# Local attention in two halves of 64 queries by 128 keys, exponentials in place in PSUM, one normalising product per parity

### Which function is being tuned?

```python
def local_attention(q, k, v):                     # q, k already l2-normed, scaled, rotated
    b, h, n, d = q.shape
    w = n // WINDOW                               # WINDOW = 64
    bq = q.reshape(b, h, w, WINDOW, d) * QK_SCALE
    bk = k.reshape(b, h, w, WINDOW, d)
    bv = v.reshape(b, h, w, WINDOW, d)
    def look_around(t):
        p = jnp.pad(t, ((0, 0), (0, 0), (1, 0), (0, 0), (0, 0)))
        return jnp.concatenate([p[:, :, :w], p[:, :, 1:]], axis=3)
    bk, bv = (look_around(bk), look_around(bv))
    ...
    sim = jnp.einsum('bhwid,bhwjd->bhwij', bq, bk)
    mask = (i < j) | (i > j + WINDOW) | (j == -1)
    sim = jnp.where(mask, -jnp.finfo(sim.dtype).max, sim)
    attn = jax.nn.softmax(sim, axis=-1)
    out = jnp.einsum('bhwij,bhwjd->bhwid', attn, bv)
    return out.reshape(b, h, n, d)

# one layer
h = shift_token(x)
q, k, v = jnp.split(h @ wqkv, 3, axis=-1)
...
x = x + o @ wo
```

### What does the change do?

A tile's scores become two halves, each 64 queries by 128 keys for each head: rows 0 to 63 of a bank see keys 0 to 127 of the kept row, rows 64 to 127 see keys 64 to 191. All four heads of one parity fit in one bank (0 or 1). The exponentials are written over the scores in PSUM, and one VectorE product of 128x512 for each parity multiplies them by the inverse sums and writes them to SBUF. The probabilities are turned in two sets of four, both into bank 2, so the second waits until the first is copied. The turns of the next tile's keys and queries now stand between these two sets, keys first, and VectorE copies the queries ahead of the odd probabilities. The values are weighed in one pass of 64 tokens each, for which GpSimd keeps a second arrangement of the values (`vw`: previous half and first half), two copies of 64x512 in place of one of 64x256; the keys' window is kept in one copy of 128x256 in place of two of 64x256.

```diff
-KEYS = WIN + TILE
+KEYS = 2 * WIN
...
-        kT = sb("kT", [P, 2, H // 2, WIN + KEYS])
+        kT = sb("kT", [P, 2, H // 2, WIN + TILE])
         v2 = carve(6 * NE + 3 * H * WIN, 2, INNER)
 
 
-        vw = sb("vw", [WIN, 2, H // 2, DH])
+        vw = sb("vw", [P, 2, INNER])
         nmx = sb("nmx", [P, H])
 
 
-        pr = carve(6 * NE, H // 2, 2 * KEYS)
+        pr = carve(6 * NE, H, KEYS)
         rsum = sb("rsum", [P, H])
         rinv = sb("rinv", [P, H])
         pT = carve(3 * NE, H, TILE)
-        pTw = carve(4 * NE, H // 2, TILE)
         oT = carve(5 * NE + INNER, INNER // P, TILE)
...
-        def place(h):
-
-            return (h % 2) * (H // 2) + h // 2
-
-        def scores_of(h):
-            o = (place(h) // 2) * CH + (place(h) % 2) * KEYS
-            return PS[:, o:o + KEYS]
-
-        def keys_of(row, odd):
-
-            return row[:, 0:KEYS] if odd else row[:, WIN:WIN + KEYS]
+        def scores_of(j):
+
+            return bank(j).rearrange("p (g k) -> p g k", k=KEYS)
...
-                    nc.gpsimd.tensor_copy(kT[0:DH, 1 - u, :, KEYS:KEYS + WIN], kT[0:DH, u, :, TILE:KEYS])
-                    nc.gpsimd.tensor_copy(kT[DH:P, 1 - u, :, 0:WIN], kT[DH:P, u, :, TILE:KEYS]).then_inc(kw_ready, 1)
+                    nc.gpsimd.tensor_copy(kT[:, 1 - u, :, 0:WIN], kT[:, u, :, TILE:TILE + WIN]).then_inc(kw_ready, 1)
...
-                    even = v2[WIN:P, u, :].rearrange("p (g e d) -> p g e d", e=2, d=DH)[:, :, 0, :]
-                    nc.gpsimd.tensor_copy(vw[:, 1 - u, :, :], even).then_inc(vw_ready, 1)
+                    nc.gpsimd.tensor_copy(vw[WIN:P, u, :], v2[0:WIN, u, :]).then_inc(vw_ready, 1)
                     pool.wait_ge(vw_ready, t + (START + 1))
+                    plain(pool)
+                    nc.gpsimd.tensor_copy(vw[0:WIN, 1 - u, :], v2[WIN:P, u, :]).then_inc(vh_ready, 1)
+                    pool.wait_ge(vh_ready, t + (START + 1))
...
                 def exps(t, j):
 
                     act.wait_ge(max_ready, 2 * t + (START + j + 1))
-                    for h in range(j, H, 2):
-                        ins = A.activation(pr[:, h // 2, j * KEYS:(j + 1) * KEYS], scores_of(h), ACT.Exp,
-                                           bias=nmx[:, place(h):place(h) + 1], accum_out=rsum[:, place(h):place(h) + 1])
+                    for g in range(H // 2):
+                        o = 4 * j + g
+                        ins = A.activation(scores_of(j)[:, g, :], scores_of(j)[:, g, :], ACT.Exp,
+                                           bias=nmx[:, o:o + 1], accum_out=rsum[:, o:o + 1])
                     ins.then_inc(p_ready, 1)
 
                 def copy_pT(t):
 
-                    act.wait_ge(pT_ps, 3 * t + (START + 1))
-                    A.copy(pT[:, 0:H // 2, :], bank(0).rearrange("p (a b) -> p a b", b=TILE)).then_inc(pT_ready, 1)
-                    act.wait_ge(pT_ps, 3 * t + (START + 3))
-                    A.copy(pTw[:, :, :], bank(2).rearrange("p (a b) -> p a b", b=TILE)).then_inc(pTw_ready, 1)
+                    act.wait_ge(pT_ps, 2 * t + (START + 1))
+                    A.copy(pT[:, 0:H // 2, :], bank(2).rearrange("p (a b) -> p a b", b=TILE)).then_inc(pT_ready, 1)
...
-                def turn_qk(t, halves=(0, 1)):
+                def turn_qk(t, halves=(1, 0)):
...
                 def masks(t, m):
 
-                    pe.wait_ge(pT_ready, t + START)
-                    pe.wait_ge(pTo_ready, t + START)
-                    pe.wait_ge(pTw_ready, t + START)
                     for j in range(2):
-                        if j:
-                            pe.wait_ge(qT_ready, t + (START + 1))
-                        for b in range(2 * j, 2 * j + 2):
-                            add(bank(b, 2 * KEYS).rearrange("p (e k) -> p e k", e=2), ident_bf[:, :],
-                                keys_of(m, j).unsqueeze(1).to_broadcast([P, 2, KEYS]), start=True)
+                        pe.wait_ge(pn_ready, 2 * t + (START + j - 1))
+                        add(scores_of(j), ident_bf[:, :], m[:, :].unsqueeze(1).to_broadcast([P, H // 2, KEYS]), start=True)
 
                 def scores(t, u):
                     pe.wait_ge(qT_ready, t + (START + 1))
                     pe.wait_ge(kT_ready, t + (START + 1))
                     pe.wait_ge(kw_ready, t + START)
-                    for h in range(H):
-                        j = h % 2
-                        rows = slice(DH * j, DH * j + DH)
-                        ins = add(scores_of(h), qT[rows, h // 2, :], keys_of(kT[rows, u, h // 2, :], j))
-                        if h >= H - 2:
-                            ins.then_inc(sim2_ps, 1)
-
-                def turn_p(t):
-
-                    for j in range(3):
-                        if j < 2:
-                            pe.wait_ge(pn_ready, 2 * t + (START + j + 1))
-                        for g in range(H // 2):
-                            o = (0, TILE + 2 * WIN, TILE)[j]
-                            ins = nc.tensor.transpose(bank(j)[:, g * P:(g + 1) * P], pr[:, g, o:o + P], ident[:, :])
-                        ins.then_inc(pT_ps, 1)
+                    plain(pe)
+                    for g in range(H // 2):
+                        for i in range(2):
+                            for j in range(2):
+                                rows, own = slice(DH * j, DH * j + DH), slice(WIN * i, WIN * i + WIN)
+                                ins = add(scores_of(j)[own, g, :], qT[rows, g, own], kT[rows, u, g, WIN * i:WIN * i + KEYS])
+                                if g == H // 2 - 1 and i:
+                                    ins.then_inc(sim2_ps, 1)
+
+                def turn_p(t, j):
+
+                    pe.wait_ge(pn_ready, 2 * t + (START + j + 1))
+                    if j:
+                        pe.wait_ge(pT_ready, t + (START + 1))
+                    else:
+                        pe.wait_ge(pTo_ready, t + START)
+                    for g in range(H // 2):
+                        ins = nc.tensor.transpose(bank(2)[:, g * P:(g + 1) * P], pr[:, 4 * j + g, :], ident[:, :])
+                    ins.then_inc(pT_ps, 1)
 
                 def weigh_v(t, u):
 
                     pe.wait_ge(v2_ready, t + (START + 1))
-                    pe.wait_ge(vw_ready, t + START)
+                    pe.wait_ge(vw_ready, t + (START + 1))
+                    pe.wait_ge(vh_ready, t + START)
                     pe.wait_ge(zb_done, t + START)
                     pe.wait_ge(pT_ready, t + (START + 1))
                     pe.wait_ge(pTo_ready, t + (START + 1))
-                    for g in range(H // 2):
-                        for j in range(2):
-                            h = 2 * g + j
-                            add(bank(6)[DH * j:DH * j + DH, g * P:(g + 1) * P], v2[:, u, h * DH:(h + 1) * DH],
-                                pT[:, (H // 2) * j + g, :], start=(g == 0))
-                    pe.wait_ge(pTw_ready, t + (START + 1))
                     plain(pe)
                     for g in range(H // 2):
-                        for j in range(2):
-                            rows = slice(WIN * j, WIN * j + WIN)
-                            h = 2 * g + j
-                            before = v2[rows, 1 - u, h * DH:(h + 1) * DH] if j else vw[:, u, g, :]
-                            ins = add(bank(6)[DH * j:DH * j + DH, g * P:(g + 1) * P], before, pTw[rows, g, :])
+                        for i, v in enumerate((vw, v2)):
+                            for j in range(2):
+                                h, o = 2 * g + j, g * P + WIN * i
+                                ins = mm(bank(6)[DH * j:DH * j + DH, o:o + WIN], v[:, u, h * DH:(h + 1) * DH],
+                                         pT[:, 4 * j + g, WIN * i:WIN * i + WIN])
                     ins.then_inc(pv_ps, 1)
...
                 def attend(t, u, off, left):
-                    turn_p(t)
+                    turn_p(t, 0)
+                    if left >= 1:
+                        turn_qk(t + 1)
+                    turn_p(t, 1)
                     if left == 0:
                         mean_squares(2 + l, range(0, 2))
                     if left >= 1:
-                        turn_qk(t + 1)
                         masks(t + 1, mask_bf)
                         scores(t + 1, 1 - u)
                     weigh_v(t, u)
...
                 def maxima(t, j):
                     dve.wait_ge(sim2_ps, 2 * t + (START + j + 1))
-                    s = PS[:, 2 * j * CH:(2 * j + 2) * CH].rearrange("p (b c) -> p b c", c=CH)[:, :, 0:2 * KEYS]
-                    V.tensor_reduce(nmx[:, 4 * j:4 * j + 4].rearrange("p (b e) -> p b e", e=2),
-                                    s.rearrange("p b (e k) -> p b e k", k=KEYS), AX_X, ALU.max,
-                                    negate=True).then_inc(max_ready, 1)
+                    V.tensor_reduce(nmx[:, 4 * j:4 * j + 4], scores_of(j), AX_X, ALU.max, negate=True).then_inc(max_ready, 1)
 
                 def copy_pT(t):
 
-                    dve.wait_ge(pT_ps, 3 * t + (START + 2))
```

(54 more changed lines are left out.)

### What does the profiler show before the change?

The page is one execution under the profiler, slowest core; times in us unless marked ns, Lnnn a source line. Parts: engine busy times, 40 slices in busy tenths (PEclk is TensorE's granted clock), DMA queues, the critical chain, the costliest instruction groups (busy, mean ns, idle before and its releaser), DMA issues.

```text
span 953.4 us, 17249 instructions
## 1 busy us (share of the span) xinstructions
PE 798.1 (84%) x4950; PEld 513.2 (54%) x4950; DVE 756.5 (79%) x2827; ACT 574.3 (60%) x1440; POOL 487.1 (51%) x376
## 2 busy tenths in 40 slices
PE   4567778788787787779778999998897999999987
PEld 3423455555555554546445766666434666766633
DVE  0939899999999999964459999997247999999533
ACT  3675455455455555554557777786635788777652
POOL 4002577777776777777124555553224555555200
PEclk9777999999999999999899999999998999999999
DMA  6700000000000000000000000000000000000001
GB/s 183 234 4 0 1 2 1 0 0 0 0 0 0 0 0 0 1 1 1 0 1 2 0 0 0 0 0 2 0 1 2 1 0 0 0 0 1 1 1 44
DMA packets 17691, 11.56 MB, mean 12 GB/s; under 512 B 6082, under 2 KB 16748, under 8 KB 17516
## 3 DMA queue, kind: packets, MB, share of 16 engines
q1 hardware_dynamic: 15932, 11.02, 3.8%
q10 hardware_dynamic: 1712, 0.01, 0.1%
HBM read 9.98 MB, written 1.05 MB: 12 GB/s over the span
## 4 chain that ended last, share of the span: by engine, by line
PE 39%; DVE 26%; ACT 19%; issue 13%; DVEq 1%; DMA 0%; SPq 0%; POOL 0%; ACTq 0%
PE PS L966 28%; DVE arena L1646 13%; ACT arena L828 9%; PE PS L1296 5%; ACT arena L711 4%; PE PS L970 4%; DVE nmx L1800 3%; DVE arena L1768 2%; DVE cand L1628 2%; PE PS L1263 2%; ACT arena L841 1%; DVE PS L1632 1%; DVE arena L1770 1%; DVE arena L1817 1%; ACT rstd L604 1%
## 5 line engine op out<-in xcount | busy, mean ns | idle before, releaser
L711 ACT COPY arena<-PS 128x512 f32<-128x512 f32 x256 | 131.7, 600 | 135.2 <-PE PS L966 135.2
L453 POOL TENSOR_TENSOR arena<-arena 128x1024 f32<-128x1024 f32 x64 | 150.8, 2357 | 110.4 <-DVE arena L1646 110.4
L966 PE MATMUL PS<-ZA,ZB 64*128 64x512 f32 x512 | 131.3, 626 | 75.3 <-DVE arena L1646 54.5
L1646 DVE SCALAR_TENSOR_TENSOR arena<-PS,thr,arena 128x1024 f32<-128x1024 f32 x128 | 158.5, 1280 | 22.1 <-ACT arena L711 19.4
L828 ACT ACTIVATE arena<-PS,nmx 128x192 f32<-128x192 f32 x256 | 103.5, 430 | 32.0 <-DVE nmx L1800 31.9
L966 PEld LDWEIGHTS PS<-ZA,ZB 64*128 64x128 f32 x512 | 50.8, 189 | 116.1 <-issue 115.9
L528 POOL TENSOR_TENSOR arena<-arena,rr 128x512 f32<-128x512 f32 x32 | 52.7, 1645 | 92.5 <-ACT rr L818 92.5
L522 POOL TENSOR_TENSOR arena<-arena 128x512 f32<-128x512 f32 x64 | 63.9, 998 | 51.7 <-ACT arena L805 49.2
L453 POOL TENSOR_TENSOR rotL<-arena 128x1024 f32<-128x1024 f32 x32 | 75.4, 2357 | 2.8
L1817 DVE TENSOR_SCALAR arena<-arena,rinv 128x192 f32<-128x192 f32 x256 | 67.8, 328 | 1.1
L970 PE MATMUL PS<-arena 128*64 128x128 f32 (+1 forms) x768 | 67.7, 278 | 0.0
(11 more groups left out here) (224 smaller groups left out, 1848.5 us busy)
## 6 DMA issues: line engine op xcount, KB each, us to landing
rot_s<-in_rotary SPq DMA_DIRECT2D x1, 2048.0 KB
wqkv_s<-in_L_ffn_wqkv SPq DMA_DIRECT2D x1, 1536.0 KB
x_tok<-in_L_attn_x SPq DMA_DIRECT2D x4, 256.0 KB, 4.2
rotL<-in_L_ffn_wq SPq DMA_DIRECT2D x1, 1024.0 KB, 7.9
out<-x_tok SPq DMA_DIRECT2D x4, 256.0 KB, 2.3
wmod_s<-in_L_wmod SPq DMA_DIRECT2D x2, 384.0 KB, 5.8
w_s<-in_L_ffn_w SPq DMA_DIRECT2D x1, 682.0 KB
arena<-in_L_ffn_expert_down SPq DMA_DIRECT2D x1, 512.0 KB, 9.6
```

Of the source, the lines that this page charges most:

```text
L453: nc.gpsimd.tensor_tensor(out, a, b, ALU.add).then_inc(added_ready, 1)
L711: A.copy(head_s[2 * p + j][:, n * CH:(n + 1) * CH], bank(2 * j + n)).then_inc(pair_ready, 1)
L966: return nc.tensor.matmul(o, w, m, start=start, stop=stop)
L1646: V.scalar_tensor_tensor(out=head_s[h], in0=PS[:, 2 * j * CH:2 * (j + 1) * CH], scalar=thr[:, u, h:h + 1], in1=head_s[h], op0=ALU.is_ge, o ...
```

### How fast was the old version?

| what | value |
|---|---|
| time, median of 3 runs | 957.41 us (956.37 to 957.94) |
| profiled execution: time, span | 955.12 us, 953.4 us |
| busy share of the span: PE, DVE, ACT, POOL | 84%, 79%, 60%, 51% |
| busy of 40 us (760 to 800, inner tiles of layer 1): PE, DVE, ACT, POOL | 38.43, 38.91, 32.10, 21.95 us |
| granted TensorE clock, same stretch | 1.00 |
| exponentials of 128x192 (L828), first and last start | 497.1 and 895.3 us |
| mean of one of them, of its accumulator read | 430 ns, 216 ns |
| maxima (L1800), 128x768 to 128x4, mean | 945 ns |

### Did it help?

Run time went up by 1.2%.

The changed kernel takes 969.57 us (969.23 to 971.45), the kernel before 957.67 us beside it; the ratio is 1.0124 (95% interval 1.0104 to 1.0145), so it is 11.9 us slower. The profiled execution's span went from 953.4 to 967.5 us.

What follows compares the result with a forecast made beforehand. An inner tile was bound by a 10.91 us loop through four engines; -0.4 - 0.25 + 0.3 to 0.6 + 0.6 us a tile gave +7 to +15 us over about 28 tiles, less some 2 us: 965 us, from 947 to 977.

Steps and rivals of the forecast that it cites:

- The exponentials: Inner tile, ScalarE: eight exponentials of 128 instead of 192 elements save an estimated 0.05 us each, 0.4 us a tile.
- The maximum ahead of the first exponential: Inner tile, ahead of the exponentials: the maximum loses a third of its elements, saving 0.25 us.
- Keys first: Inner tile, TensorE: keys wait for GpSimd's scaling, so VectorE gets the queries 0.6 us later, 0.3 if scaling collides less.
- The 0.45 us that the prediction read for four transposes: Inner tile, TensorE: turning keys and turning queries were taken at 0.45 us each after the wait for GpSimd's scaling.
- The odd probabilities' copy: Inner tile: this copy, until now hidden ahead of the queries' copy, stands behind it and adds 0.6 us.
- The sum: Inner tile: the loop's savings and additions together, +0.25 to +0.55 us a tile, +7 to +15 us over about 28 tiles.
- The ends of the layers: Ends of the two layers: they give back some 2 us of the kernel's time.
- normalising: Inner tile, VectorE: falls from four products, 1.0 us together, to one of 0.68 us, but isn't what ends last.
- The strongest case on the other side: GpSimd's scaling uncontended and early, exponentials in place cheaper than estimated: loop about 10.6 us, kernel 948 us; faster given 0.25.

### Why was the prediction right?

It said 965 us, slower with a chance of 0.70; the kernel takes 969.57 us, 11.9 us slower than the 957.67 us of the kernel before.

The main cause is the order, not the halves (the scores of 64 queries by 128 keys, with the exponentials in PSUM and one normalising product per parity). The change turns the next tile's keys ahead of its queries and both ahead of the odd probabilities. Keys wait for GpSimd's scaling, so GpSimd entered the loop that sets an inner tile, the queries and the odd probabilities stand behind it, and that loop went from 10.91 to 11.64 us. With queries turned first again, and nothing else altered, the kernel took 955.4 us; with the whole order of before it took 953.87 us; and the kernel before with keys first alone took 984.97 us. The halves are a gain: with the old order and a bank of its own for each set of turned probabilities the kernel took 921.91 us. Which of its parts gives how much was not tried by itself; the exponentials, for one, became shorter and moved to PSUM at once.

Point by point, over one inner tile:

- The exponentials were to save 0.4 us. From the first start to the end of the last they take 2.99 us for 3.33: 0.34.
- The maximum ahead of the first exponential was to save 0.25 us. From its start to that exponential it is 0.27 us less.
- Keys first was to put the queries' copy 0.3 to 0.6 us later behind the last exponential. It came 0.74 us later (4.21 us for 3.47). This term was sized too small: GpSimd's scaling ended 3.03 us behind the last exponential, and from the start of the eight transposes to the copy it took 1.13 us, not 0.9. The 0.45 us that the prediction read for four transposes is what four add to a stream that is already running; the first four behind a wait take 0.66 us from start to end.
- The odd probabilities' copy, moved behind the queries', was to add 0.6 us. It added 0.61.
- The sum is +0.74 us in this tile (0.77 us in the mean), where +0.25 to +0.55 was forecast: the loop's sum was too small, and over 27 tiles it cost 21 us of span, not 7 to 15.
- The ends of the layers were to give back 2 us. They gave back about 7, of which 4.8 at the start of layer 1, where the kernel before had waited on VectorE's normalising and the granted clock was at 0.50 of full speed (1.2 in place of 2.4 GHz) from about 731 to 737 us; in the changed kernel it stayed at 1.00. The prediction held normalising to be off the path; there it was on it, and took 1.83 and 1.92 us for the four products of a parity, where one product of 0.68 us stands now.

How the 4.8 us divide can be read from the kernel before with keys turned first: its clock stayed at 1.00 in that tile, although TensorE waited there in the same way (1.93 us for VectorE's products), and the tile still took 13.76 us, for 15.04 in the kernel before and 10.26 in the changed one. The line with its wait (the same eight transposes took 1.97 us at the lower clock):

```profile
749.49 1.09 PE L1296 MATMUL PS<-ident,arena 128*128 128x128 f32 x8 [1.93 <-DVE arena L1817]
```

So with the same clock and the same order of keys and queries the change's shorter work is worth 3.5 us there, 2.2 of them between the last exponential and the queries' copy, and about 1.3 us are left for the clock and that order together.

So the direction was for the right reason, but that the total came within 5 us is in part luck: two terms were too small, with opposite signs. The strongest case on the other side, in which GpSimd scales early and alone, didn't come about: the scaling took 1.55 us in the inner tiles.

Why 1.55 us: the same instruction took 1.04 us at the start of layer 1 of the changed kernel, where it began 0.42 us ahead of VectorE's scaling of the queries, and there VectorE's took 1.18 us. In the inner tiles VectorE's started first (807.14, GpSimd's 807.18) and took 0.69. In both places the one that starts second takes about half a microsecond more:

```profile
737.57 1.04 POOL L516 TENSOR_TENSOR arena<-arena,rr 128x512 f32<-128x512 f32 x1 [0.80 <-ACT rr L807]
737.99 1.18 DVE L1773 TENSOR_TENSOR arena<-arena,rr 128x512 f32<-128x512 f32 x1
```

The Trainium skill, SBUF — State Buffer, section "SBUF: two separate sides", says that a VectorE operation with two SBUF inputs and a GpSimd operation share one exclusive pair of ports, and that the one that starts first keeps it for its whole instruction. The trace agrees: 0.51 us more for GpSimd when it is second, 0.49 us more for VectorE when it is, a little less than the 0.65 and 0.62 us that the first still had to run. In the inner tiles of the kernel before, GpSimd's scaling took 1.69 us though it began ahead of VectorE's scaling (788.64 against 788.75): there VectorE's last normalising product, from SBUF to SBUF, was still running, to 788.83.

What the forecast didn't see at all is that both sets of probabilities now pass through one bank. In the changed order that is free, since the wait for the keys hides it (a bank for each set gave 970.84 us). With the old order it costs 32 us (953.87 against 921.91 us), which is why putting the order back alone gained only 0.5% over the kernel before. In the kernel of 921.91 us GpSimd's scaling is still on the chain that ends last, as 4% of the span.

### What carries over to other kernels?

When a change reorders an in-order engine's program, ask of each item put forward what it waits for: here one swap of keys and queries pulled an engine that had been uncritical into the loop and cost 0.91 us of a 10.9 us tile in the kernel before. Half of that is the keys' own turn ahead of the queries', half the wait and the new start behind it. Saved buffers are paid for where the order becomes tight: two results through one bank are free only while another wait covers the copy. When every single term of a change is smaller and the kernel is slower, undo order and work separately before dropping the work.

### What did the runs show of the hardware?

- In an unbroken stream on TensorE, 128x128 fp32 transposes ended 0.11 us after one another (each lasts 0.27 us and overlaps its neighbours), so four of them added 0.45 us. Behind a wait the first lasted 0.33 us and the first four took 0.66 us from start to end. The granted clock was 1.00 in both.
- A VectorE instruction on a tile of 128x16, which took 0.17 us before, took 0.79 us in the changed kernel, where it now starts while GpSimd's sum of the keys' rotated parts (1.71 us) is running, and it ends 0.03 us after that. It is off the loop, but its own size says nothing of its time:

```profile
L1762 DVE TENSOR_SCALAR ss<-ss 128x16 f32<-128x16 f32 x10 | 7.9, 791 | 0.0
```

- Thirty-two products of 64x64 by 64x128 (scores in halves) took 1.10 us, where sixteen of 64x128 by 64x192 took 1.57 us: twice the instructions, two thirds of the multiplications, 70% of the time.
- A normalising product of 128x192 from SBUF to SBUF on VectorE took 0.31 us, but 1.15 us at the start of layer 1 of the kernel before, where it began beside a GpSimd sum of 1.26 us and ended 0.11 us after it; that is how four of them came to 1.83 us. The product of 128x512 that reads the exponentials from PSUM took 0.68 us in the changed kernel, wholly inside a GpSimd sum (735.50 to 736.77), and 0.68 to 0.69 us in the inner tiles.
